# A cross-attention kernel on one core: the prologue reordered (first loads, warm-up matmuls, statistics of pair 1, Wv and o)

### What is the reference?

```python
def _cma(x1, x2, ...):                      # x1: text 128x256, x2: 128x128, E = 256
    x1n = _ln(x1, ln1_g, ln1_b)
    x2n = _ln(x2, ln2_g, ln2_b)
    q = x1n @ Wq + bq; k = x2n @ Wk + bk; v = x2n @ Wv + bv
    attn = softmax(einsum('bqe,bke->bqk', q, k) * E ** -0.5)
    return einsum('bqk,bke->bqe', attn, v) @ Wo + bo

out_a = _cma(text, audio, a_...)            # audio = ctx_512
out_v = _cma(text, video, v_...)            # video = fside
output = out_a + out_v + text
return _ln(output, ln_g, ln_b) @ fc_W + fc_b + output      # 64 batches, float32
```

### What does the change do?

SyncE no longer loads `cols` first (ACT's queue does) and loads Wk ahead of pair 0 instead of with Wv behind it. The x tile and the two context tiles of a pair get semaphores of their own. The warm-up is 8 matmuls of a constant tile instead of 12 transposes of the identity. DVE takes the context statistics of pair 1 out of period -2 and puts them into period -1, behind `m_lo` and `xT_lo`; ahead of that, in period -3, pair 0 keeps its place. ACT makes `m_hi` ahead of `xT_hi`, and in period -1 it takes `v2T` and `uT` ahead of the normalised x of pair 1. PE turns Wv behind the transposes of pair 0, and makes o(0) behind the scores of pair 0.

```diff
@@ block.sync
-            sp.dma_start(cols[:, :], vector_cols).then_inc(cols_in, 16)
             for a in range(2):
                 sp.dma_start(wq[:, a, :, :], ...).then_inc(wq_in[a], 16)
...
-                arrived = loaded[s % RING]
-                sp.dma_start(x_all[...], ...).then_inc(arrived, 16)
+                arrived = raw_loaded[s % RING]
+                sp.dma_start(x_all[...], ...).then_inc(x_loaded[s % RING], 16)
...
-            run_periods(sp, period, 4, 5, before={-4: load_wkv, -3: load_wo, -2: load_wf})
+            load_wkv(0)
+            run_periods(sp, period, 4, 5, before={-4: load_wv, -3: load_wo, -2: load_wf})
@@ block.scalar
+            act.dma_start(cols[:, :], vector_cols).then_inc(cols_in, 16)
...
+                if is_period(t, -1):
+                    make_m_hi()
                 if is_pair(t + 1):
                     xn_high(t, v)
-                if is_period(t, -1):
-                    make_m_hi()
...
                 if is_pair(t + 1):
                     take_cT(t, v)
+                if is_period(t, -1):
+                    make_v2T()
+                    take_uT(t, v)
...
-                if is_pair(t + 1):
+                if is_pair(t + 1) and not is_period(t, -1):
                     take_uT(t, v)
...
-            run_periods(act, period, 3, 2, before={-2: make_q2T, -1: make_v2T})
+            run_periods(act, period, 3, 2, before={-2: make_q2T})
@@ block.vector
-            dve.memset(mean_dt[:, :], 1.0 / DT)
+            dve.memset(mean_dt[:, :], 1.0 / DT).then_inc(consts_made, 1)
...
+            def raw_stats(p, s):
+                dve.wait_ge(raw_loaded[s % RING], 8 * (p - s % RING) + 32)
+                for i in range(4):
+                    last = dve.bn_stats(in_bn[:, s % 2, 2 + i, :], raw[:, s % RING, i // 2, i % 2, :])
+                last.then_inc(in_bn_done, 1)
+                wait_pairs(dve, in_norm_ready, p - 1)
+                dve.wait_ge(in_bn_done, p + 1)
+
+            def aggregate_in(w):
+                for i in range(6):
+                    last = dve.bn_aggr(in_mv[:, w, i, :], in_bn[:, w, i, :])
+                last.then_inc(in_mv_done, 1)
...
+                if is_period(t, -1):
+                    make_m_lo()
                 if is_pair(t + 1):
                     dve.wait_ge(xhi_ready, t + 1 + 1)
                     dve.tensor_tensor(flat(xT_lo[v]), ...)
                 if is_period(t, -1):
-                    make_m_lo()
+                    raw_stats(1, 1)
+                    aggregate_in(1)
...
-                    dve.wait_ge(loaded[(s + 3) % RING], 12 * (t + 3 - (s + 3) % RING) + 48)
+                    dve.wait_ge(x_loaded[(s + 3) % RING], 4 * (t + 3 - (s + 3) % RING) + 16)
...
+                if is_pair(t + 3) and not is_period(t, -2):
+                    raw_stats(t + 3, s + 3)
...
+                if is_pair(t + 3) and not is_period(t, -2):
+                    aggregate_in(v)
@@ block.tensor
-            pe.wait_ge(ident_made, 2)
+            pe.wait_ge(consts_made, 1)
             for _ in range(WARM_UP):                 # 12 before, 8 now
-                pe.transpose(bank_f[:, 0:P], ident[:, :], ident[:, :])
+                pe.matmul(bank_f[:, 0:P], mean_dt[:, :], mean_dt[:, :], start=True, stop=True)
...
             turn(0, bank_k, k_turned)
-            turn(1, bank_v, v_turned)
...
                 if is_period(t, -1):
-                    make_o(0)
+                    turn(1, bank_v, v_turned)
...
                     last.then_inc(s_done, 1)
+                if is_period(t, 0):
+                    make_o(0)
```

More of the change, by code:

```diff
@@ L38 @@
 P = 128
-WARM_UP = 12
+WARM_UP = 8
 RING = 4
@@ L163, in xattn_kernel @@
         hi_made, lo_made = sem("hi_made"), sem("lo_made")
-        loaded = [sem(f"loaded{s}") for s in range(RING)]
+        x_loaded = [sem(f"x_loaded{s}") for s in range(RING)]
+        raw_loaded = [sem(f"raw_loaded{s}") for s in range(RING)]
         stored = [sem(f"stored{s}") for s in range(2)]
@@ L257, in load @@
                 wait_pairs(sp, cn_ready, p - RING + 1)
-                arrived = loaded[s % RING]
-                sp.dma_start(x_all[:, bass.ds(p, 1), :, :], x_pairs[bass.ds(p, 1)].rearrange("p s b d -> s p b d")).then_inc(arrived, 16)
+                arrived = raw_loaded[s % RING]
+                sp.dma_start(x_all[:, bass.ds(p, 1), :, :], x_pairs[bass.ds(p, 1)].rearrange("p s b d -> s p b d")).then_inc(x_loaded[s % RING], 16)
                 sp.dma_start(raw[:, s % RING, 0, :, :], c_pairs[bass.ds(p, 1)].rearrange("p s b d -> s (p b) d")).then_inc(arrived, 16)
@@ L273, in period, with load_wkv, load_wv @@
                     load(t + 5, s + 5)
-            def load_wkv():
-                for i in range(2):
-                    sp.dma_start(wkv[:, :, i, :], w_kv[:, i].rearrange("a p e -> p a e")).then_inc(wkv_in[i], 16)
+            def load_wkv(i):
+                sp.dma_start(wkv[:, :, i, :], w_kv[:, i].rearrange("a p e -> p a e")).then_inc(wkv_in[i], 16)
+            def load_wv():
+                load_wkv(1)
             def load_wo():
@@ L713, in make_f_means @@
             def make_f_means():
-                pe.wait_ge(consts_made, 1)
                 pe.wait_ge(rows_in, 16)
@@ L723, in make_o @@
             def make_o(a):
+                pe.wait_ge(consts_made, 2)
                 pe.wait_ge(rows_in, 16)
```

### Where does the old version spend its time?

One profiled execution on the slowest core, in us unless ns is written; L12 is line 12 of the kernel. 1 busy time (PEld: TensorE's weight loads), 2 busy tenths in 40 slices (PEclk: granted clock), 3 DMA queues, 4 the chain that ended last, 5 costly groups with the idle time before them and its releaser, 6 DMA issues.

```text
span 277.6 us, 7661 instructions
## 1 busy us (share of the span) xinstructions
PE 268.6 (97%) x2254; PEld 263.0 (95%) x2254; DVE 229.9 (83%) x766; ACT 215.7 (78%) x596; POOL 190.9 (69%) x424
## 2 busy tenths in 40 slices
PE   6999999999999999999999999999999999999884
PEld 6887899999999999999999999999999999999864
DVE  3676889988988889889898898989898898966593
ACT  2666898889888888889888888888988888886641
POOL 1578588777788777777778777777778877753130
PEclk9999999999999999999999999999999999999999
DMA  6954220433333232343333232333343311001112
GB/s 197 333 149 120 77 78 1 116 115 118 113 113 99 66 101 76 112 113 113 113 113 109 70 92 90 94 113 113 113 113 113 101 50 40 14 26 39 41 53 98
DMA packets 36882, 27.22 MB, mean 98 GB/s; under 512 B 2305, under 2 KB 36865, under 8 KB 36866
## 3 DMA queue, kind: packets, MB, share of 16 engines
q1 hardware_dynamic: 36866, 27.03, 32.5%
HBM read 18.63 MB, written 8.39 MB: 97 GB/s over the span
## 4 chain that ended last, share of the span: by engine, by line
PE 85%; ACT 3%; POOL 3%; issue 3%; DMA 2%; DVE 2%; SPq 1%; DVEq 0%; POOLq 0%; ACTq 0%
PE bank_s L817 10%; PE bank_ac L827 9%; PE bank_f L750 5%; PE bank_f L761 5%; PE bank_u L843 5%; PE bank_u L848 5%; PE bank_f L751 5%; PE bank_y L859 5%; PE bank_y L863 5%; PE bank_y L858 5%; PE bank_u L844 5%; PE bank_pT L740 5%; PE bank_xT L795 5%; PE bank_ac L783 5%; PE bank_cT L806 5%
## 5 line engine op out<-in xcount | busy, mean ns | idle before, releaser
L347 POOL TENSOR_TENSOR attn<-exps,inv_sum 128x512 f32<-128x512 f32 x31 | 32.3, 1042 | 38.0 <-DVE inv_sum L573 37.9
L340 POOL TENSOR_SCALAR cn<-raw,in_rstd,in_offset 128x128 f32<-128x128 f32 x128 | 56.7, 457 | 0.4
L433 ACT ACTIVATE exps<-bank_s,neg_max 128x128 f32<-128x128 f32 x128 | 45.2, 371 | 2.0 <-DVE neg_max L557 2.0
L306 POOL TENSOR_TENSOR in_rstd<-in_var_eps,minus_half 128x6 f32<-128x6 f32 x32 | 42.4, 1324 | 2.5
L399 ACT ACTIVATE yT_hi<-bank_ac 128x512 fp32r<-128x512 f32 x29 | 17.3, 598 | 33.9 <-PE bank_ac L783 33.9
L447 ACT ACTIVATE yn<-y,y_offset,y_rstd 128x256 f32<-128x256 f32 x63 | 35.1, 622 | 2.6 <-POOL y_offset L310 2.6
L420 ACT ACTIVATE xn<-x_all,in_offset,in_rstd 128x256 f32 (+1 forms) x64 | 35.3, 614 | 2.2 <-POOL in_offset L310 2.1
L843 PE MATMUL bank_u<-xT_hi,m_hi 128*128 128x256 f32 x128 | 35.8, 302 | 0.1
L827 PE MATMUL bank_ac<-attnT,cn 128*128 128x128 f32 x256 | 34.0, 276 | 0.2 <-DVE yT_lo L562 0.2
L750 PE MATMUL bank_f<-f_hi,yT_hi 128*128 128x256 f32 x126 | 32.6, 282 | 1.4 <-ACT yT_hi L399 1.4
L817 PE MATMUL bank_s<-cT,uT 128*128 128x128 f32 x256 | 33.9, 275 | 0.0
(11 more groups left out here) (133 smaller groups left out, 771.8 us busy)
## 6 DMA issues: line engine op xcount, KB each, us to landing
x_all<-in_x SPq DMA_DIRECT2D x32, 256.0 KB, 2.9
out<-result SPq DMA_DIRECT2D x31, 256.0 KB, 2.2
raw<-in_ctx SPq DMA_DIRECT2D x32, 128.0 KB, 2.8
raw<-in_fside SPq DMA_DIRECT2D x32, 128.0 KB, 3.0
wq<-in_Wq SPq DMA_DIRECT2D x2, 256.0 KB, 3.8
wkv<-in_Wkv SPq DMA_DIRECT2D x2, 256.0 KB, 5.5
wo<-in_Wo SPq DMA_DIRECT2D x1, 512.0 KB, 6.3
wf<-in_fc_W SPq DMA_DIRECT2D x1, 256.0 KB, 5.9
```

The lines of the kernel that those rows point to most:

```text
L306: pool.tensor_tensor(rstd, var_eps, minus_half[:, 0:rows], ALU.pow).then_inc(rstd_done, 1)
L340: last = pool.tensor_scalar(cn[:, r, a, b, :], raw[:, r, a, b, :], in_rstd[:, w, i:i + 1], in_offset[:, w, i:i + 1], ALU.mult, ALU.add)
L433: last = act.activation(exps[:, w, i, :], bank_s[:, i * P:(i + 1) * P], ACT.Exp, bias=neg_max[:, w, i:i + 1], accum_out=exp_sum[:, w, i:i ...
```

### What were the times without the change?

| what | value |
|---|---|
| time, median of 3 runs | 277.7 us |
| span of the profiled execution | 277.6 us |
| PE busy in the span | 268.6 us (97%) |
| DVE, ACT, POOL busy | 83%, 78%, 69% |
| granted TensorE clock, 0 to 56 us | 1.00 of full |
| PE busy in the stretches 0-7, 7-14, 14-21, 21-28, 28-35 us | 4.89, 6.47, 6.92, 7.00, 6.69 us |
| a copy of a 128x512 bank on ACT (L399) | 598 ns each |
| DMA moved, 0-7 and 7-14 us | 198 and 333 GB/s |

### Faster or slower?

The kernel now needs 2.1% more time.

| | before | after |
|---|---|---|
| time, median | 277.61 us (4 runs, 277.42 to 277.88) | 283.70 us (4 runs, 283.57 to 284.2) |
| ratio | | 1.0214, 95% interval 1.0199 to 1.0229 |
| span of the profiled execution | 277.6 us | 281.8 us |
| PE busy | 268.6 us | 269.4 us |

The change costs 6.1 us. The spans differ only by 4.2 us, for the profiled execution of before was not a typical one: 13 later runs of that kernel had spans of 275.5 to 276.9 us (median 276.0) at times 1.8 us above their spans, and the changed kernel's profiled run too was timed 1.8 us above its span (283.57 against 281.8). So typical executions differ by 5.8 us of span. With that constant, a span of 277.6 us would go with a time of about 279.4 us (an estimate), above all 30 recorded times of that kernel, of which the longest is 278.75. What made the shown one longer follows under the first experiment.

The account below looks back on a forecast made before the run. TensorE hardly rests from 15 us, so the prologue's idle time before pair 0's scores moves the end, less later absorption. Scores 1.6 and o(0) 1.7 make 3.3: 277.7 + 3.3 - 1.0 = 280.0 us, range 277.9 to 281.8.

Parts of the forecast that it names:

- Pair 1's statistics, scalars and tiles fall behind, its tiles ready at 20.7 us: Pair 1's context chain, queued behind m_lo and xT_lo, would end at 20.7 us against 18.63 before.
- u of pair 0 starts about 1 us sooner: Prologue on PE: early gaps end, so u of pair 0 may start about 1 us sooner.
- The scores of pair 0 come 1.6 us later: PE, once at pair 1's transposes at 19.19 us, reaches pair 0's scores about 1.6 us later, idle after u.
- o(0) adds about 1.7 us behind the scores: o(0), once made at 15.5 us while PE partly waited, now follows pair 0's scores and adds about 1.7 us.
- Periods 1 and 2 absorb 1.0 us: PE idle time of some 0.4 us in each period, plus shorter ACT queues, takes 1.0 us off the loss.
- The clock: PE idle after u was foreseen as delay only; the prediction gave no term for slower matmuls behind it.
- The way to a faster kernel: Early context 0 and steadier warm-up keep pair 1 on time, gaps before 15 us count: 276.3 us; chance of faster 0.13.

Follow-up runs that it names:

- the first experiment: The kernel before with only `cols` loaded from ScalarE's queue instead of SyncE's: 277.55 us against 277.83, ratio 0.999.

### Why the prediction missed: right mechanism, one term missing, one too hopeful, and a late yardstick

The main cause of the 6.1 us is a stretch of 3.13 us in which TensorE stands idle ahead of pair 1's transposes. It costs three times: pair 1's transposes and the scores of pair 0 come 2.26 us later, TensorE's clock then halves for 3.3 us (1.67 us), and o(0) has been moved out of that very stretch to a place where nothing hides it (1.59 us). The stretch comes about because the change makes pair 1's context statistics wait for m_lo and xT_lo, so that GpSimd's scalars and tiles follow late. With the three moves undone (statistics, o(0), and ScalarE's uT of pair 0 ahead of the normalised x of pair 1) and everything else of the change kept, the kernel took 278.25 us against 277.83 of before.

The account compares two profiled executions of typical length (the kernel before with only its cols load on another queue, 276.2 us of span at an unchanged time, and the changed kernel, 281.8; timed at 278.03 and 283.57). Its terms are: transposes of pair 1's contexts 17.90 to 20.16 us, 2.26 us later; the clock 1.67, read from the run with useless matmuls in the gap; o(0) 1.59, its length in that run. The sum is 5.52 us, and the next x transposes moved by 5.52 us (24.06 to 29.58) and the spans by 5.6.

- *Pair 1's statistics, scalars and tiles fall behind, its tiles ready at 20.7 us.* Right, and shown: they were ready at 20.10. With the statistics alone put back the time fell by 2.9 us to 280.8, part of which is the clock, which then held at that place. TensorE still idled for 1.66 us there, behind ScalarE's new order (uT of pair 0 ahead of the normalised x of pair 1), which the prediction gave no price.
- *u of pair 0 starts about 1 us sooner.* It started 2.6 us sooner than in the profile of before (14.62 against 17.23 us) and 1.3 us sooner than in the typical one (15.93), and that did not pay, since TensorE only waited longer behind it.
- *The scores of pair 0 come 1.6 us later.* (Its own figures, tiles at 20.7 and transposes once at 19.19, give 1.5.) Between the profiles of before and after the change it was 0.97 us for the transposes ahead of them, for pair 0's normalised x was ready at 12.5 us and not at 13.4 at the earliest, as assumed; between typical executions it was 2.26. The prediction took its starting points from one profiled execution of before in which TensorE's matmuls went at half rate until 12.8 us; that one had pair 1's transposes 1.3 us later than a typical one and a span 1.6 us above the median of 276.0. Its sum was then put on top of a median that has no such delay. A span of 277.6 us and times of 277.42 to 277.88 look alike, but typical executions with such times have spans near 276.
- *o(0) adds about 1.7 us behind the scores.* Right: 1.59 us in the run with useless matmuls in the gap. With o(0) alone moved into the gap the time fell by 2.7 us to 280.99, the clock included.
- *Periods 1 and 2 absorb 1.0 us.* This term of the sum failed: nothing was absorbed. From the x transposes of period 1 to the first yn transposes it took 13.39 us before (25.36 to 38.75) and 13.38 after (29.58 to 42.96). TensorE's idle times of 0.2 to 0.4 us there end with ScalarE's xn and yn of later pairs (0.24 and 0.39 us in the changed kernel, 0.22 and 0.38 before), which moved along with TensorE, so here such waits were no reserve. A likely reason, not tested, is that ScalarE's work in turn waits for TensorE's banks.
- *The clock.* This is the larger failed step of the sum: "the scores of pair 0 come about 1.6 us later, while PE stands idle after u". The idle time was foreseen and priced only as a delay; slower matmuls behind it were put at nothing. The granted clock stood at 1.00 up to 19.4 us and at 0.50, that is 1.2 in place of 2.4 GHz, from 20.8 to 24.1. With the gap filled by useless matmuls it stayed at 1.00 and the same work took 1.67 us less; the whole kernel was 1.3 us faster. The Trainium skill, "TensorE: Matmul & The Clock Gate", section "Part 1: The HAM clock gate", says that the clock has these two levels and that idle time brings the lower one; the trace agrees, with 3.13 us of idle time ahead of the fall, which came 1.4 us after the matmuls had begun again.
- *The way to a faster kernel: an early context 0, and a steadier warm-up that raises TensorE's real rate sooner.* Against the profile of before both happened in part (pair 0's x was ready 0.85 us sooner, and the matmuls were at full rate from about 7 us in place of 12.8); against the typical execution x was 0.53 us sooner and the rate later (7 against 5.3 us). Neither helped: pair 1 hangs on the chain behind xT_lo.

The prediction added 1.6 us for the scores and 1.7 us for o(0) to 277.7 us and took off 1.0. With nothing absorbed these 3.3 us give 281.0 us; with 1.67 us more for the clock, 282.7. The clock term alone would have given 281.7, still 2.0 us short. Of the last 1.0 us, 0.6 is the late starting point (1.3) less what two terms had too much (1.6 for 0.97 and 1.7 for 1.59); 0.4 is the distance of the typical profile, timed at 278.03, from the median of before, 277.61. This last split rests on single profiled executions and is good to some tenths only.

What stays open: how the remaining 0.4 us of the kernel with three moves undone divides between Wv, loads, warm-up and the small moves on ScalarE and VectorE was not tried, and the interval of its ratio begins at 1.0000. ScalarE's order was not undone by itself. And why TensorE's matmuls went at half rate until 12.8 us in the one profiled execution of before is not known.

### What carries over to other kernels?

Before work is moved out of an idle stretch of the limiting engine, look at what ends that stretch: here VectorE's statistics of the next pair, which had run in the shadow of the weights, were put on the chain that the stretch waits for, and the filler was taken away at the same time. Price an idle stretch of TensorE like the one of 3.13 us here twice, once as delay and once as slow matmuls behind it (1.67 us here). A filler can remove the second price: useless matmuls brought 1.3 us back, and o(0) in the same place 2.7 us, as it also left the place where it cost. And check the profiled execution's span against other runs before its clock readings are used as starting points: where time less span is a constant (1.8 us here), the span tells whether it is a typical one.

### What did the runs show of the hardware?

- The granted clock in the record does not tell all at the start: in the profiled execution of before it reads 1.00 from 0 to 56 us, yet a block of eight 128x128 matmul records took 2.05 us at 9.25 us and 1.92 us at 11.09 us, and the same blocks took 1.05 to 1.13 us in the seven other profiled executions, the earliest at 6.35 us. The Trainium skill, "TensorE: Matmul & The Clock Gate", section "Seeing it yourself", warns that the clock events in traces have been unreliable; here the durations of equal matmuls were the better witness.
- Shorter idle stretches of TensorE were followed by a fall of the granted clock in some profiled executions and not in others. After 2.23 us ahead of the m matmuls it read 0.50 from 11 to 14 us in the changed kernel with `cols` loaded from SyncE, and 2.19 us did the same with the statistics put back; 1.63 us (o(0) moved into the gap) and 1.73 us (three moves undone) left it at 1.00.
- A second DMA queue for one small load cost nothing that could be measured: 277.55 against 277.83 us (ratio 0.9976 to 1.0005).
